# Routing for the next expert section: other steps of the block loop, and three TensorE pieces moved inside a step

**Trace summary.** One profiled execution on the slowest core, in us unless ns is written; L12 is line 12 of the kernel. 1 busy time (PEld: TensorE's weight loads), 2 busy tenths in 40 slices (PEclk: granted clock), 3 DMA queues, 4 the chain that ended last, 5 costly groups with the idle time before them and its releaser, 6 DMA issues.

```text
span 1278.6 us, 23636 instructions
## 1 busy us (share of the span) xinstructions
PE 904.3 (71%) x8077; PEld 718.3 (56%) x8138; DVE 652.3 (51%) x1784; ACT 539.0 (42%) x967; POOL 203.2 (16%) x228
## 2 busy tenths in 40 slices
PE   3187898675299998999898991666776587673443
PEld 1045565433299988899898990444554464451222
DVE  5064576645532313323133251665865677676887
ACT  3122232231166766666576662222322233244642
POOL 8011010000204222242222403110110011000000
PEclk9998898987599999999999995878988998895555
DMA  4852350048113222232222316324423532300000
GB/s 132 125 81 49 48 79 14 1 129 262 42 58 90 72 83 73 75 95 66 81 75 74 102 57 119 53 39 63 70 53 45 82 59 61 41 2 1 0 17 17
DMA packets 106115, 85.71 MB, mean 67 GB/s; under 512 B 10512, under 2 KB 96272, under 8 KB 106000
## 3 DMA queue, kind: packets, MB, share of 16 engines
q1 hardware_dynamic: 101584, 74.71, 27.4%
q0 software_dynamic: 4416, 9.45, 2.6%
HBM read 53.28 MB, written 29.80 MB: 65 GB/s over the span
## 4 chain that ended last, share of the span: by engine, by line
PE 33%; DMA 26%; DVE 14%; POOL 10%; issue 7%; ACT 5%; SPq 5%; ACTq 0%; POOLq 0%; DVEq 0%
DMA big<-parts_k 18%; PE bank L1320 7%; PE bank L1330 7%; SPq L322 5%; POOL slots_x L1144 3%; POOL scratch_b L1152 3%; DMA parts_k<-qkp 3%; DVE x_all L597 2%; PE bank L463 2%; PE bank L458 2%; DMA rest<-slots_x 2%; PE bank L441 2%; PE bank L433 1%; DMA scratch_b<-slots_y,small 1%; PE bank L454 1%
## 5 line engine op out<-in xcount | busy, mean ns | idle before, releaser
L546 ACT ACTIVATE scratch_e<-bank,score_scale 128x1024 f32<-128x1024 f32 x96 | 106.9, 1113 | 318.7 <-PE bank L468 201.2
L615 DVE TENSOR_REDUCE nmax<-bank 128x8 f32<-128x1024 f32 x96 | 117.4, 1223 | 183.7 <-PE bank L441 182.9
L1330 PE MATMUL bank<-big,qkp 128*128 x1472 | 197.8, 278 | 6.7 <-ACT qkp L1352 5.9
L1320 PE MATMUL bank<-qkp 128*128 128x128 f32 x1472 | 198.6, 279 | 5.3 <-ACT qkp L1346 3.4
L1320 PEld LDWEIGHTS bank<-qkp 128*128 128x128 f32 x1472 | 181.7, 194 | 9.2 <-ACT qkp L1346 5.0
L1330 PEld LDWEIGHTS bank<-big,qkp 128*128 128x128 f32 x1472 | 179.8, 193 | 9.7 <-issue 9.5
L1369 DVE COPY qkp<-bank 128x128 f32<-128x128 f32 x184 | 53.4, 290 | 230.5 <-PE bank L1311 200.0
L1346 ACT COPY qkp<-big 128x512 f32 x184 | 113.7, 618 | 81.3 <-issue 63.7
L1352 ACT ACTIVATE qkp<-bank 128x512 f32<-128x512 f32 x184 | 109.0, 592 | 40.4 <-PE bank L1320 31.2
L1144 POOL DMA_INDIRECT slots_x<-scratch_b,small x64 | 62.1, 970 | 205.4 <-DVE small L1272 188.4
L458 PE MATMUL bank<-big 128*128 128x128 bf16 x768 | 79.1, 229 | 8.9 <-DVE mx L661 6.1
(11 more groups left out here) (254 smaller groups left out, 1473.9 us busy)
## 6 DMA issues: line engine op xcount, KB each, us to landing
rest<-slots_x SPq DMA_DIRECT2D x40, 256.0 KB
big<-parts_q SPq DMA_DIRECT2D x72, 128.0 KB
big<-parts_k SPq DMA_DIRECT2D x72, 128.0 KB
slots_y<-scratch_b SPq DMA_DIRECT2D x20, 256.0 KB
slots_y<-chunks SPq DMA_DIRECT2D x20, 256.0 KB
parts_q<-qkp SPq DMA_DIRECT2D x12, 384.0 KB, 2.5
parts_k<-qkp SPq DMA_DIRECT2D x12, 384.0 KB, 3.5
big<-in_L_ffn_W SPq DMA_DIRECT2D x1, 4096.0 KB, 20.7
```

Source lines behind the costliest of these rows:

```text
L546: act.activation(probs[g % 2][:, 1024 * half:1024 * half + 1024], bank[1][:, :], ACT.Exp, scale=score_scale[:, s:s + 1]).then_inc(exp_done, 1)
L615: dve.tensor_reduce(nmax[:, 8 * half:8 * half + 8], heads(bank[0][:, :]), AX.X, ALU.max, negate=True).then_inc(s_free, 1)
L1320: mm = pe.matmul(pb(2 + j % 2)[:, P * c:P * c + P], w1_block[j % 2][:, P * c:P * c + P], xsT_sb[j % 2], start=True, stop=True, skip_group_ ...
L1330: mm = pe.matmul(pb(6 + j % 2)[:, 0:D], hT_sb[j % 2][:, P * c:P * c + P], w2_sb[:, bass.ds(e + P * c, D)], start=(c == 0), stop=(c == FC - 1))
```

**Starting point.**

| what | us |
|---|---|
| time, median of 3 runs | 1279.18 |
| lowest and highest | 1278.93, 1288.25 |
| the profiled execution's own time | 1280.36 |
| its span in the profile | 1278.6 |
| TensorE matmuls busy over the span | 904.3 (71%) |
| VectorE, ScalarE, GpSimd busy | 652.3, 539.0, 203.2 |
| the 1472 matmuls by W1 (L1320) and the 1472 by W2 (L1330) | 198.6, 197.8 |
| share of the chain that ended last: PE, DMA, DVE, POOL | 33%, 26%, 14%, 10% |

**Computes.**

```python
def _unipool_layer(xt, router, W1, W2):       # xt: 2048 x 128, 16 experts
    logits = xt @ router
    probs = jax.nn.softmax(logits, axis=-1)
    w = jnp.max(probs, axis=-1)
    idx = jnp.argmax(probs, axis=-1)
    def body(acc, params):
        w1, w2, i = params                    # 128 x 512, 512 x 128
        h = jax.nn.silu(xt @ w1) @ w2
        sel = jnp.where(idx == i, w, 0.0)
        return (acc + sel[:, None] * h, None)
    out, _ = jax.lax.scan(body, jnp.zeros_like(xt), (W1, W2, jnp.arange(W1.shape[0])))
    return out
...
xt, _ = jax.lax.scan(step, xt, routers)       # four routers, one after the other
```

**Modification.** The table of steps is written anew: weigh0 goes from step 5 to 7, weigh1 from 7 to 9, both groups of logits come in step 10, shift and choose in 11, onehot and count in 12, sum and starts stay in 13, slots and positions come in 14, and weight, compare and blocks one step earlier. The three pieces turn0, turn1 and count are issued on TensorE between the W1 matmuls and the W2 matmuls of a step and no longer behind both. No instruction is added or taken away, and the engines' other work stays where it was.

```diff
--- before.py
+++ after.py
@@ -1069,9 +1069,10 @@
         PREP_STEPS = 8 + 2 + 2
 
 
-        ROUTE = {5: ["weigh0"], 6: ["turn0"], 7: ["weigh1"], 8: ["turn1", "logits0"], 9: ["logits1"], 10: ["shift"],
-                 11: ["choose", "onehot"], 12: ["count"], 13: ["sum", "starts"], 14: ["slots"], 15: ["positions"],
-                 17: ["weight"], 18: ["compare"], 19: ["blocks"]}
+        ROUTE = {7: ["weigh0"], 8: ["turn0"], 9: ["weigh1"], 10: ["turn1", "logits0", "logits1"], 11: ["shift", "choose"],
+                 12: ["onehot", "count"], 13: ["sum", "starts"], 14: ["slots", "positions"],
+                 16: ["weight"], 17: ["compare"], 18: ["blocks"]}
+        AMID = ("turn0", "turn1", "count")
 
         FINISH = {7: [0], 8: [1], 9: [2], 11: [3], 12: ["begin"], 14: ["newton"], 15: ["scale0"], 16: ["scale1"]}
 
@@ -1320,6 +1321,9 @@
                         mm = pe.matmul(pb(2 + j % 2)[:, P * c:P * c + P], w1_block[j % 2][:, P * c:P * c + P],
                                        xsT_sb[j % 2], start=True, stop=True, skip_group_check=True)
                     mm.then_inc(h_ready, 1)
+                for part in parts_at(s, t):
+                    if part in AMID:
+                        route_pe(pe, s + 1, l + half, 1 - half, part)
                 if in_flight(s, t, half, 2):
 
                     b, j, h = in_flight(s, t, half, 2)
@@ -1331,7 +1335,8 @@
                                        w2_sb[:, bass.ds(e + P * c, D)], start=(c == 0), stop=(c == FC - 1))
                     mm.then_inc(y_ready, 1)
                 for part in parts_at(s, t):
-                    route_pe(pe, s + 1, l + half, 1 - half, part)
+                    if part not in AMID:
+                        route_pe(pe, s + 1, l + half, 1 - half, part)
 
         def moe_act(act, s, l, half):
             if isinstance(s, int) and s == 0:
```

**Effect.** New time over old: 1.0097, so slower.

The changed kernel takes 1295.03 us (median of 20 runs) against 1283.33 us (20 runs of the kernel before beside them): a ratio of 1.0097, 95% interval 1.0077 to 1.0117, which is about 12 us slower. The profiled spans, 1278.6 and 1290.4 us, show the same difference, 11.8 us. The kernel before took 1279.18 us in its first three runs, 4 us less than in the twenty, so the two medians of twenty are the ones to compare.

A forecast was written before the change was run, and what follows sets the result against it. TensorE was taken to set the pace in the expert sections, with the path to the load landing at the same moment. Six sections plus 2 us, section 0 about 1 us, less over-counted overlap, gave 1281 us (1272 to 1288).

The forecast's parts named there:

- The turns save 1.1 us in a section.: Expert sections: TensorE's waits for weigh0 (0.41 us) and weigh1 (0.71 us) go, as both should be ready in time: minus 1.1 us.
- The count waits about 2.8 us.: Step 12: TensorE reaches the count near 534.3, VectorE's onehot ends near 537.1, so TensorE waits about 2.8 us.
- The waits for ScalarE vanish behind that, so the net cost is 1.5 us in a section.: Exponential's detour: waits of 0.48 us (W1 copy) and 0.84 us (SiLU) vanish behind the count's wait, leaving plus 1.5 us.
- TensorE loses about 0.4 us in a section.: Each section: minus 1.1 us at the turns and plus 1.5 us at the count, so TensorE loses about 0.4 us.
- The positions come 0.4 us earlier.: Routing: no block copy's wait between slots and positions, so positions come perhaps 0.4 us earlier, but TensorE doesn't profit.
- The loop's return leaves TensorE idle for some 3.3 us, which hides an earlier load.: Loop's return: TensorE idles 3.29 us there, which also hides an earlier load.
- The strongest slower way was a late scatter, 2 us in each section, 1294 us.: Seven sections: the count's wait delays positions, scatter and load end 2 us later, 1294 us; slower by over 1%: chance 0.08.

**Why the prediction was wrong.**

The forecast was 1281 us (1272 to 1288), and 1295.03 us was measured. The main cause of the 12 us is TensorE's clock. The change puts one wait of 2.9 us on TensorE, ahead of the count of tokens per expert, which needs VectorE's table of which token goes to which expert. Behind it the granted clock fell from 1.00 to 0.50 (from 2.4 to 1.2 GHz) for 3.4 or 6.8 us in six of seven sections. With the wait left as it is and filled with idle matmuls of constants, the clock stayed at 1.00 and the kernel took 1.0003 (0.997 to 1.0037) of the time before, against 1.0097 (1.0077 to 1.0117) without them. The mean clock over the whole kernel was 0.870 in the 20 executions of the changed kernel, 0.879 in the 10 with the wait filled and 0.878 in 25 of the kernel before. The Trainium skill, "TensorE: Matmul & The Clock Gate", Part 1, says that TensorE's clock is gated between these two levels by how busy it has been; this trace agrees, with granted clocks of 1.00 and 0.50 and no other.

Point by point:

- *The turns save 1.1 us in a section.* Right in kind: turn0 and turn1 no longer wait. It was too small, since I read one section and the waits vary (1.1 us in sections 1, 3 and 5, 1.8 to 2.0 in 2, 4 and 6). Steps 6 to 11, which hold the turns, gave back 10.7 us in all, 9.0 of them the waits themselves, where 6.6 had been reckoned.
- *The count waits about 2.8 us.* Right: 2.88 us.
- *The waits for ScalarE vanish behind that, so the net cost is 1.5 us in a section.* Too small. A wait of about 0.6 us stayed ahead of the W2 matmuls. It was not ScalarE, which the profile names, but TensorE's load of the W2 offset into a register, which stood behind the count in program order: with that load moved ahead of the count, and the wait filled, the step shrank by 0.64 us. With the clock kept at 1.00, steps 12 to 15 cost 14.2 us more than before in seven sections (81.0 against 66.8), where 10.5 had been reckoned.
- *TensorE loses about 0.4 us in a section.* This is the step that failed. The sum added waiting times as if the matmuls behind a wait ran as fast as before. The lower clock behind the wait cost another 11.6 us: steps 12 to 15 take 92.6 us, and 81.0 with the wait filled. Without it the forecast of 2 to 3 us more would have held (the kernel with the wait filled, 1.0003, has it inside its interval), but partly by luck: the gain at the turns and the cost at the count were both put too small, by 4.1 and 3.7 us, and these errors cancel.
- *The positions come 0.4 us earlier.* Not in the changed kernel: in section 3 their last instruction ends 39.3 us behind the start of the section, against 37.1 before, and it is later in every routed section, by 0.3 to 3.2 us. The block copies between which VectorE works out the positions follow TensorE's steps, and the slow steps delay them. With the wait filled the positions came 0.3 to 1.1 us earlier than before in five of the sections 1 to 6, so there the step of the forecast was right.
- *The loop's return leaves TensorE idle for some 3.3 us, which hides an earlier load.* Right as far as the traces show: that idle time is still 3.36 us, and in a kernel where the profile names no load as its releaser it is there as well.
- *The strongest slower way was a late scatter, 2 us in each section, 1294 us.* The time is nearly that, but the mechanism is another. In the changed kernel TensorE has no idle time at all before the first transpose of sections 2, 4, 6 and 7, so no load came late there, and with the count as late as it was and only the gap filled, the loss is gone.

How the parts share it: with only the places inside the step changed, and the old table kept, the kernel took 1.0129 (1.0066 to 1.0192) of the time before: TensorE reached turn0 and turn1 before the weighed rows were there, and waited 16.4 us for them against 9.0. With the new table and the turns inside the step, but the count behind the W2 matmuls, it took 0.9965 (0.9925 to 1.0005), and with the count one step later 0.9915 (0.9868 to 0.9962). So the new table is sound, and what costs is the count's place in it: issued one step later, where what it needs is there without a wait, it leaves the kernel faster than before the change.

Left open: why the clock stayed up in section 0 behind the same wait, and why in some sections the low stretch is twice as long. The stretches at half clock at the loop's returns differ from run to run as well (3.4 us in all before, 10.2 after, 6.8 with the wait filled, 13.7 with the count one step later), and no run set them apart.

**What to carry to other kernels.**

A wait on TensorE can cost more than its length, when the matmuls behind it run at half clock, so price a change that gathers several short waits into one long one by the granted clock behind it, not by the sum of the waits. Place a piece that needs another engine's result where that result is already there, with whole groups of matmuls still to be issued ahead of the wait, and put register loads for the next matmuls ahead of it too. Read more than one turn of a loop before taking a wait from it: here the odd and the even sections differed by 0.8 us.

**What the runs showed of the hardware.**

- TensorE's granted clock fell from 1.00 to 0.50 behind idle times of 2.88 us (six of six, but not behind one of 2.79 us), 1.98 us, and once 1.32 us. Behind 1.99 us it stayed up in one section and behind 1.98 us it fell in the next, and behind ten waits of 1.1 to 2.0 us for the weighed rows it stayed up, so the length of the wait alone doesn't decide. The Trainium skill, "TensorE: Matmul & The Clock Gate", "HAM oscillation — how this bites in real kernels", warns of waits for data that let the clock fall again and again. The traces agree, and they show it for waits shorter than the DMA waits of about 3 to 5 us that it tells of.
- Eleven fp32 matmuls of constants, 2.62 us of useless work in each of seven sections, took the changed kernel from 1.0097 to 1.0003 of the time before.
- A register load on TensorE with the register operations behind it shows with 0.64 us behind a wait: that is what the step shrank by when they were moved ahead of it. The profile named another engine's last event as the releaser. The Trainium skill, "DMA: Bandwidth & Descriptors", "Latency and other measured facts", gives `tensor_load` a floor of about 600 ns. The trace doesn't bear that out: the load alone took 0.30 us (median of 184), so by the measurement the floor is lower here, and the 0.64 us are the load and what follows it together.
